# A DLRM tower: row variances from a Gram matrix, feature mixing ahead of the embedding, two samples per interaction product, 16 pieces

**Profile.** One profiled execution on the slowest core, in us unless ns is written; L12 is line 12 of the kernel. 1 busy time (PEld: TensorE's weight loads), 2 busy tenths in 40 slices (PEclk: granted clock), 3 DMA queues, 4 the chain that ended last, 5 costly groups with the idle time before them and its releaser, 6 DMA issues.

```text
span 265.1 us, 5053 instructions
## 1 busy us (share of the span) xinstructions
PE 184.7 (70%) x1804; PEld 134.3 (51%) x1804; DVE 128.7 (49%) x388; ACT 145.7 (55%) x585; POOL 101.8 (38%) x108
## 2 busy tenths in 40 slices
PE   0468302027977496787798698889899799886865
PEld 0346301013246275574556597555698466762363
DVE  5804000013279735969543467954367964683000
ACT  0255001028357856676768657886988797740132
POOL 4877777716172724745474455640000000000000
PEclk9999955556997957759999899999999999997999
DMA  6465112104310100111110001110000000000000
GB/s 163 122 157 171 41 25 64 29 11 113 119 20 10 27 10 17 26 18 22 22 22 16 19 20 23 24 20 0 0 0 2 3 2 1 4 5 3 0 2 0
DMA packets 7765, 8.97 MB, mean 34 GB/s; under 512 B 3617, under 2 KB 4769, under 8 KB 7746
## 3 DMA queue, kind: packets, MB, share of 16 engines
q0 software_dynamic: 3328, 3.41, 6.9%
q1 hardware_dynamic: 4418, 5.31, 6.8%
HBM read 8.59 MB, written 0.00 MB: 32 GB/s over the span
## 4 chain that ended last, share of the span: by engine, by line
PE 46%; issue 20%; ACT 15%; DVE 10%; another core or an unknown queue 8%; ACTq 0%; DVEq 0%
PE pU L324 11%; PE pT L369 10%; DVE zr L568 6%; PE pY L300 5%; PE pZ L315 5%; PE pU L343 3%; ACT yn L440 3%; PE pU L408 3%; ACT junk L456 2%; PE pV L343 2%; PE pU L350 2%; ACT znT L495 1%; PE pU L328 1%; DVE t L579 1%
## 5 line engine op out<-in xcount | busy, mean ns | idle before, releaser
L279 POOL DMA_INDIRECT rows<-in_tables,idx x104 | 101.6, 977 | 74.4 <-PE pY L304 35.6
L369 PE MATMUL pT<-wexp,yn 128*128 128x192 f32 (+4 forms) x256 | 53.7, 347 | 9.1 <-issue 8.0
L369 PEld LDWEIGHTS pT<-wexp,yn 128*128 128x128 f32 x256 | 44.2, 224 | 15.9 <-issue 11.2
L300 PE MATMUL pY<-wsc,rowsT 128*128 128x256 f32 x96 | 37.6, 480 | 17.9 <-issue 15.9
L579 DVE SCALAR_TENSOR_TENSOR t<-pT,cols,bias 128x512 f32<-128x512 f32 x32 | 23.7, 740 | 29.3 <-remote 25.8
L440 ACT ACTIVATE yn<-pY,yrs 128x128 f32<-128x128 f32 x96 | 29.9, 366 | 11.6 <-DVE yrs L555 8.4
L324 PE MATMUL pU<-wg,zr 128*128 128x512 f32 x64 | 32.2, 628 | 3.7 <-DVE zr L568 3.3
L464 ACT COPY rowsT<-pY 128x128 f32<-128x128 f32 x48 | 12.0, 251 | 39.5 <-remote 21.9
L300 PEld LDWEIGHTS pY<-wsc,rowsT 128*128 128x128 f32 x96 | 19.4, 235 | 26.2 <-issue 25.8
L315 PE MATMUL pZ<-T 128*32 128x34 f32 x1024 | 18.8, 204 | 19.8 <-issue 19.7
L568 DVE COPY zr<-zs 32x128 f32<-32x128 f32 x128 | 29.5, 231 | 1.7
(11 more groups left out here) (98 smaller groups left out, 203.2 us busy)
## 6 DMA issues: line engine op xcount, KB each, us to landing
wl_sb<-in_wl SPq DMA_DIRECT2D x4, 512.0 KB
rows<-in_tables,idx POOLq DMA_INDIRECT x104
w_sb<-in_w SPq DMA_DIRECT2D x5, 256.0 KB
dense_sb<-in_dense_t SPq DMA_DIRECT2D x1, 512.0 KB
w_sb<-in_w SPq DMA_DIRECT2D x1, 512.0 KB
z<-zs SPq DMA_DIRECT2D x32, 4.0 KB
wsi_sb<-in_wsi_rows SPq DMA_DIRECT2D x1, 208.0 KB
wd_sb<-in_wd_t SPq DMA_DIRECT2D x1, 128.0 KB
```

The costliest lines, as they stand in the source:

```text
L279: pool.indirect_dma_start(out=rows[:, c // 2, (c % 2) * D:(c % 2 + 1) * D], out_offset=None, in_=tables, in_offset=bass.IndirectOffsetOnAx ...
L300: mm(embedded(j), rowsT[:, j, :], wsc[:], start=True, stop=True).then_inc(y_done, 1)
L369: got = mm(pT[m % 2][:, PJ * (a - SBANK * m):PJ * (z + 1 - SBANK * m)], yn[:, j, c % 2, :], wexp[:, c % TW, a - lo:z + 1 - lo, :], start=f ...
```

**Timings so far.**

- time, median of 3: 217.96 us
- profiled execution, span: 265.1 us
- instructions: 5053
- PE (TensorE matmul) busy: 184.7 us, 70%
- DVE (VectorE) busy: 128.7 us, 49%
- ACT (ScalarE) busy: 145.7 us, 55%
- POOL (GpSimd) busy: 101.8 us, 38%
- chain that ended last: PE 46%, issue 20%, ACT 15%, DVE 10%
- mean granted TensorE clock: 0.884

**Task.**

```python
e = stack([tbl_f[ids[:, f]] for f in range(26)], axis=1)        # 512 x 26 x 64
x = layer_norm(dense_t @ Wd.T, gd, bd)                           # 512 x 128
y = layer_norm(einsum('bnd,ed->bne', e, Ws), gs, bs)             # over the 128 embedded values
y = layer_norm(einsum('bne,pn->bep', y, Wsi), gsi, bsi)          # over the 32 projections
T = concatenate([x[:, None, :], swapaxes(y, 1, 2)], axis=1)      # 512 x 33 x 128
Z = einsum('bnd,bmd->bnm', T, T)[:, TRIL_I, TRIL_J]              # 528 pairs
z = layer_norm(Z @ Wl.T, gl, bl)[:, :384]
h = concatenate([z, dense_t], axis=1)
h = maximum(h @ W_top1 + b_top1, 0)                              # 512 wide
h = maximum(h @ W_top2 + b_top2, 0)                              # 256 wide
y = h @ W_top3
```

**Modification.**

- The first norm needs only a scale per row, since the centring is in the weights. The variance of a row is now r'Gr with the 64x64 Gram matrix G of the centred embedding weights: transposed rows times G on TensorE, times the rows, summed on VectorE. The raw rows are scaled by it and mixed over features in 64 columns (`mix`), and only the mixed sums are embedded (`embed`), 64 rows by 512 columns twice per piece, on top of a bias that ScalarE writes into PSUM beforehand.
- `rows` holds all 104 chunks, so no gather waits for a buffer.
- An interaction product takes two samples (64 by 67 columns), in two column halves of TensorE; each unordered pair of projections is kept once ("folded", with a predicated copy), so the linear layer takes 5 products instead of 9.
- The re-laying out is done by products with slices of the identity (`relay`), with no DMA and no per-quadrant copies.
- The samples are taken in 16 pieces of 32, skewed over the engines in unrolled code (no loop). PSUM has one buffer each of pR, pV, pU, pM (one bank) and pY, pZ (two banks).
- Load order: the linear layer's weights are one load, W_top1 and W_top2 follow the second and third piece's transposes.

In every engine's loop the steps of a block's upper layers (`relaid`, `upper_norm`, `upper_turned`, `first_relu`, `second_relu`, `answered` and so on) stand between those of the pieces, three to four turns of the loop in all.

The diff, cut to its core (`-` before, `+` after):

```diff
-            for k in range(NBLK):
-                for c in range(NC):
-                    if k and c % 2 == 0:
-                        pool.wait_ge(r_done, NPAIR * (k - 1) + c // 2 + 1)
+            for i in range(NPIECE):
+                for n, c in enumerate(piece_chunks(i)):
+                    g = chunk(i, c)
                     pool.indirect_dma_start(
-                        out=rows[:, c // 2, (c % 2) * D:(c % 2 + 1) * D], out_offset=None, in_=tables,
-                        in_offset=bass.IndirectOffsetOnAxis(ap=idx[:, NC * k + c:NC * k + c + 1], axis=0),
+                        out=rows[:, g, :], out_offset=None, in_=tables,
+                        in_offset=bass.IndirectOffsetOnAxis(ap=idx[:, g:g + 1], axis=0),
...
-                    mm(embedded(j), rowsT[:, j, :], wsc[:], start=True, stop=True).then_inc(y_done, 1)
...
+            def weigh(i):
+                pe.wait_ge(r_sb, i + 1)
+                if i >= 1:
+                    pe.wait_ge(v_mul, i)
+                n = len(piece_chunks(i))
+                for j in range(len(gathered[i])):
+                    w = D * min(2, n - 2 * j)
+                    got = mm(pV[:, P * j:P * j + w], rowsT[:, i % 2, P * j:P * (j + 1)], gram[:, P - w:P],
+                             start=True, stop=True)
+                got.then_inc(v_done, 1)
+            def mix(i):
+                pe.wait_ge(r_scaled, i + 1)
+                if i >= 1:
+                    pe.wait_ge(u_sb, i)
+                both = [list(bank_parts(2 * (i % 2) + h)) for h in range(2)]
+                for n in range(len(both[0])):
+                    for h in range(2):
+                        c, k, a, w = both[h][n]
+                        got = mm(pU[D * h:D * (h + 1), PJ * a:PJ * (a + w)], rows[:, chunk(i, c), :],
+                                 wexp[:, c, k:k + w, :], start=n == 0, stop=n == len(both[0]) - 1,
+                                 skip_group_check=True)
+                got.then_inc(u_done, 1)
+            def embed(i):
+                pe.wait_ge(u_sb, i + 1)
+                pe.wait_ge(y_bias, i + 1)
+                for h in range(2):
+                    got = mm(pY[:, 512 * h:512 * (h + 1)], wsg[D * h:D * (h + 1), :], uT[D * h:D * (h + 1), :],
+                             start=False, stop=True, skip_group_check=True)
+                got.then_inc(y_done, 1)
+            def interact(i):
+                pe.wait_ge(t_scaled, i + 1)
+                if i >= 1:
+                    pe.wait_ge(z_fold, i)
...
+                for g in range(NG):
+                    for h in range(2):
+                        t = PS // 2 * i + 2 * g + h
+                        got = mm(pZ[64 * h:64 * h + 64, P * g + LEAD:P * g + GAP], T[:, t, SC:], T[:, t, :],
+                                 start=True, stop=True)
+                got.then_inc(z_done, 1)
+            def relay(k):
+                pe.wait_ge(z_fold, PPB * (k + 1))
...
+                for s in range(4):
+                    for r in range(4):
+                        got = mm(pM[PJ * r:PJ * (r + 1), P * s:P * (s + 1)], ident[:, PJ * s:PJ * (s + 1)],
+                                 zf[:, k % 2, :, 1 + s % 2, QC * r:QC * (r + 1)].rearrange("p g c -> p c g"),
+                                 start=True, stop=True)
+                got.then_inc(m_done, 1)
...
+            for i in range(LAST):                                   # TensorE
+                if i < NPIECE:
+                    turn(i)
+                if 0 <= i - 1 < NPIECE:
...
+                    mix(i - 1)
+                if i < NPIECE:
+                    weigh(i)
+                for k in range(NBLK):
+                    if i == fold_step(k) + 1:
+                        relay(k)
+                    if i == fold_step(k) + 2:
+                        turn_upper(k)
+                    if i == fold_step(k) + 3:
+                        second_layer(k)
+                if 0 <= i - 1 < NPIECE:
...
+                    embed(i - 1)
+                if 0 <= i - 2 < NPIECE:
...
+                    interact(i - 2)
...
+                for k in range(NBLK):
+                    if i == fold_step(k) + 1:
...
+                        linear(k)
+                    if i == fold_step(k) + 2:
...
+                        first_layer(k)
+                    if i == fold_step(k) + 3:
+                        answer(k)
...
+            def biased(i):                                          # ScalarE
+                if i >= 1:
+                    act.wait_ge(t_scaled, i)
+                a.copy(pY[:].rearrange("p (h n) -> p h n", h=2),
+                       bias[:].unsqueeze(1).to_broadcast([P, 2, SB * PJ])).then_inc(y_bias, 1)
+            def squares(i):
+                act.wait_ge(y_done, i + 1)
+                if i >= 1:
+                    act.wait_ge(t_var, i)
+                a.activation(t2[:].rearrange("p s q -> p (s q)"), pY[:], ACT.Square).then_inc(t_sq, 1)
...
+            for i in range(LAST + 1):                               # ScalarE
+                if i < NPIECE:
+                    turned(i)
...
+                if 0 <= i - 1 < NPIECE:
+                    sums(i - 1)
...
+                if i < NPIECE:
+                    row_deviation(i)
...
+                if 0 <= i - 1 < NPIECE:
+                    squares(i - 1)
+                if 0 <= i - 2 < NPIECE:
+                    low_columns(i - 2)
+                if 0 <= i - 1 < NPIECE:
+                    deviation(i - 1)
+                if 1 <= i < NPIECE:
+                    biased(i)
...
+            def row_variance(i):                                    # VectorE
+                m = len(piece_chunks(i))
+                dve.wait_ge(v_done, i + 1)
+                v.tensor_tensor(prod[:, 0:m, :], pV[:, 0:D * m].rearrange("p (c d) -> p c d", d=D), rows_of(i),
+                                ALU.mult).then_inc(v_mul, 1)
...
+                v.tensor_reduce(out=rvar[:, 0:m], in_=prod[:, 0:m, :], op=ALU.add, axis=AX.X).then_inc(r_var, 1)
+            def rows_scaled(i):
...
+                v.tensor_tensor(rows_of(i), rows_of(i), rrs[:, 0:m].unsqueeze(2).to_broadcast([P, m, D]),
+                                ALU.mult).then_inc(r_scaled, 1)
+            def variance(i):
...
+                v.tensor_reduce(out=tvar[:], in_=t2[:], op=ALU.add, axis=AX.X).then_inc(t_var, 1)
+            def scaled(i):
+                dve.wait_ge(t_std, i + 1)
+                v.reciprocal(trs[:], tsd[:]).then_inc(t_inv, 1)
+                dve.wait_ge(t_inv, i + 1)
+                h = PS // 2
+                v.tensor_tensor(T[:, h * i:h * (i + 1), SC:].rearrange("p t (b q) -> p t b q", b=2),
+                                pY[:].rearrange("p (t b q) -> p t b q", b=2, q=PJ),
+                                trs[:].rearrange("p (t b) -> p t b", b=2).unsqueeze(3).to_broadcast([P, h, 2, PJ]),
+                                ALU.mult).then_inc(t_scaled, 1)
...
+            for i in range(LAST + 1):                               # VectorE
+                if i < NPIECE:
+                    row_variance(i)
...
+                if i < NPIECE:
+                    rows_scaled(i)
+                if 0 <= i - 1 < NPIECE:
+                    variance(i - 1)
+                if 0 <= i - 2 < NPIECE:
+                    fold(i - 2)
+                if 0 <= i - 1 < NPIECE:
+                    scaled(i - 1)
```

More of the change, by code:

```diff
@@ L1 @@
-import functools
 from contextlib import ExitStack
@@ L108, in build @@
         xT = sb("xT", [P, B])
[L109 to L126, removed]
+        rows = sb("rows", [P, NBLK * NC, D])
+        rowsT = sb("rowsT", [P, 2, 512])
+        prod = sb("prod", [P, 7, D])
+        rvar = sb("rvar", [P, 7])
+        rsd = sb("rsd", [P, 7])
+        rrs = sb("rrs", [P, 7])
+        uT = sb("uT", [P, 512])
+        t2 = sb("t2", [P, PS, PJ])
+        tvar = sb("tvar", [P, PS])
+        tsd = sb("tsd", [P, PS])
+        trs = sb("trs", [P, PS])
+        T = sb("T", [P, B // 2, NCOL])
+        zf = sb("zf", [P, 2, BG, 3, HC])
+        zr = sb("zr", [P, QC, P])
+        z9 = sb("z9", [P, B])
         ujunk = sb("ujunk", [P, UO])
@@ L194, in embedded @@
[L194 to L237, removed]
+        def fold_step(k):
+            return PPB * k + PPB - 1 + 2
+        LAST = fold_step(NBLK - 1) + 4
+        WL_STEP, S_STEP, ROW_STEP = 2, 3, 4
@@ L239, in samples, with chunk, rows_of, bank_parts @@
+        def chunk(i, c):
+            return TW * (i // 2) + c
+        def rows_of(i):
+            cs = piece_chunks(i)
+            return rows[:, chunk(i, cs[0]):chunk(i, cs[-1]) + 1, :]
+        def bank_parts(m):
+            for c in range(first_chunk(m), last_chunk(m) + 1):
+                lo, hi_ = chunk_samples(c)
+                a, z = max(lo, SB * m), min(hi_, SB * (m + 1) - 1)
+                yield c, a - lo, a - SB * m, z - a + 1
         def samples(k):
-            return bass.ds(k[0] * P + k[1] * P, P)
+            return slice(P * k, P * (k + 1))
```

(101 more changed lines are left out.)

638 lines of the change are left out of this document (285 added, 353 removed).

**After the run.** The changed kernel takes 227.58 us (median of 4, 226.62 to 227.97), the kernel before 218.62 us (4 runs beside it): the ratio is 1.04, with a 95% interval of 1.034 to 1.046. It is 4% slower. Medians and ranges here are of all executions of a kernel, the ratios leave out its slow ones (over 1.5% above its fastest).

A forecast was written before the change was run, and what follows sets the result against it. The chain through the single pY and the gathers were to pace the loop about equally: 20 + 15/4 x 37 = 159, plus 18 and 24, is 201 us profiled; times 218/235 gives 186 us, range 168 to 207.

The forecast's parts named there:

- The forecast's chain: New loop through the single pY: embed, square, reduce, deviation and reciprocal, scale, refill, gaps; some 7.5 us a piece.
- The upper layers: Layers after the pieces of each block: to add 6 to 9 us a block, 24 us for the last block.
- About 46 us a block: Steady loop of the kernel before, in profiled time, set against 37 us a block after the change.
- the factor from profiled to timed microseconds: Last step of the forecast: 201 us profiled times 218/235 gives 186 us.
- the first piece: Start of the changed kernel: first piece at 20 us.
- the tail: After the last piece is turned at 159 us: two and a half pieces (18 us), last block's upper layers (24 us).
- Free gathers: Gathers freed of TensorE: 0.94 + 0.30 us each, 8.1 us a piece, 129 us in all, pacing the loop about equally.
- Two halves of TensorE: 64-row embedding halves side by side would halve 32 us; the mixing products' 64-column halves may overlap too.
- TensorE's sum: TensorE's total work in the changed kernel: between unchanged and 35 us less.
- The removed work: Half the embedding columns per pair, four of nine 512-column products per block (about 16 us), 128 small copies, DRAM relay.
- The slower way that was named: Halves don't overlap, upper layers add in full: 250 us profiled, 232 timed; chance of slower 0.10.

**Why the prediction was wrong.**

186 us (168 to 207) was forecast, 0.82 for faster; the kernel took 227.6 us against 218.6 before.

**The main cause.** The forecast's chain held only the steps that touch pY. In the changed loop ScalarE refills pY with the bias only when the piece before is scaled, and the copy of the next piece's transposed rows stands behind that refill; TensorE then makes the row-variance products and only then the embedding. So the copy (0.5 us) and the products (1.3 us) joined the chain through pY, in each plain piece (one with no upper layers beside it) TensorE stood still for 2.6 us and its clock fell to half for the embedding that followed (2.08 us instead of 1.13); in the piece after it TensorE stood still for 1.9 to 3.0 us once more. With that one copy moved ahead of the refill, nothing else changed, the kernel took 214.4 us, 2% faster than before: 13 us, more than the whole loss of 9.

**The size of a piece.** The forecast had the chain at 7.5 us, with embedding 1.3, square, reduce, root, scale and refill in it; a plain piece took 9.15 us. Each of these was right to within 0.2 us but the embedding; what was missed were steps that have no data to do with pY and are in the chain by the order of their engines alone. With the upper layers of three blocks left out, the loop still took 8.7 us a piece, 34.7 us a block. The upper layers, put at 6 to 9 us a block, came at 8.6. So a block of the steady loop was 43.4 us and not 37, and from the first transposes to those of the last piece (15 pieces, the early ones shorter) it took 157 us, not 139: 18 us.

**The kernel before read off a disturbed profile.** About 46 us a block was taken from a profile whose span was 265 us at a time of 218. In a second profile of the same kernel, with a span of 217.8 us, a block took 39.0 us, with TensorE 90% busy at the full clock. The first profile held nearly that figure too. Its last scalings of blocks 2, 3 and 4 stand at

```profile
155.12 0.69 DVE L550 TENSOR_TENSOR T<-t,trs 128x512 f32<-128x512 f32 x1
...
196.78 0.69 DVE L550 TENSOR_TENSOR T<-t,trs 128x512 f32<-128x512 f32 x1
...
232.94 0.69 DVE L550 TENSOR_TENSOR T<-t,trs 128x512 f32<-128x512 f32 x1
```

so its last two blocks took 41.7 and 36.2 us, against 40.1 and 36.2 in the second; of the 47.3 us between the spans 37.9 had been lost by the end of block 1 and 7.8 in block 2. The gain that was to come from 46 to 37 was 39 to 37 at best. The same error made the last step of the sum wrong, the factor from profiled to timed microseconds: a profile without disturbance shows none (226.2 against 227.6 us for the changed kernel), so multiplying by 218/235 took off 15 us that nothing stood behind. Left at 201 it would still have been 27 us too low.

**The sum.** 186 + 15 for the factor + 18 for the longer pieces + 2 for the first piece (21.7 against 20 us) + 5 for the tail (47 against 42 us) is 226, the measured span.

**Free gathers.** The gathers were to pace the new loop about as much as the chain does. Their own pace of 0.94 + 0.30 us held, and they ended at 137 us, but the last piece's rows were transposed only at 179 us: they paced nothing. That TensorE had held them up before was wrong as well: they ended at 135 us in the kernel before, and GpSimd waited 35.6 us for transposes in the disturbed profile, 0.9 us in the other, and the kernel before with a buffer for every gather took 218.9 us, the same as without.

**What was right.** Two halves of TensorE do work side by side: 16 mixing passes of 64 to 192 columns take 1.25 us, and four passes of 64 rows by 512 columns 1.13 us, where two full ones take 1.02. TensorE's sum stayed within the forecast of "unchanged to 35 us less", at the poor end (170.5 us busy against 172.4), in part because some of it ran at half clock (granted clock 0.902 on average, against 0.945). The removed work was real, and in the wrong place: VectorE and ScalarE, which the change relieved by 22 and 53 us, limited nothing by their busy time. The order of a few of ScalarE's steps did. Of the 9.15 us of a plain piece 5.6 us are steps of ScalarE and VectorE and 3.4 us products. The Trainium skill, TensorEngine Tiling (Array Packing), PSUM Bottleneck, says that packing speeds up TensorE but not the evacuation of PSUM. The trace agrees: the four embedding passes in halves take 1.13 us at the full clock, the three passes over pY in PSUM (refill, square and scaling) 3.3 us.

**The slower way that was named** (232 us, by pieces of 9.5 us) came near the time for other reasons: it had the halves not overlapping, and they do. What made the piece 9.15 us was the order and the clock.

**Where TensorE does bind.** With both copies ahead of the refill (the transposed rows and the mixed sums), a plain piece took 6.6 us, but those beside the linear and the first network layer 12.5 and 13.0 us, even with the waits of the upper layers moved out of the embedding's way (213.9 us); TensorE was busy for 10.4 and 11.0 us of them. Spreading the products over more turns took it to 208.2, and taking the third block's one turn earlier to 206.3 us (ratio to the kernel before 0.940, 0.935 to 0.945). So the redesign is worth 6% once its copies come first and its upper layers are spread. The low clock is a part of the loss of its own: 66 products that nothing reads, put into the idle stretches of six pieces of the changed kernel, took it from 227.6 to 222.2 us. What remains open: what the low clock costs in the pieces and the tail without such products, and whether a second pY would give more, as no run had one.

**What to carry to other kernels.**

When a loop has one buffer for its longest-lived result, write down for every engine the steps in program order, and follow the loop through the order as well as through the data: a 0.5 us copy that needed nothing from the buffer cost 13 us of 228, because it stood behind a refill that did. The Trainium skill, Perfetto Trace Analysis, Optimization Strategy, says that the same gap repeating on the engine that should be saturated can mean too few buffers; here it repeated, 2.6 us in every plain piece, and an order was enough: with the copy moved these waits fell from 25.4 to 2.9 us in all. And before a profile is used as the base of a difference, hold its span against the timed runs: one that is 22% longer is no base to take differences from.

**What the runs showed of the hardware.**

- Work with no purpose can pay: 66 added products in TensorE's idle stretches took 5.4 us off (227.6 to 222.2 us). In the plain pieces the clock stayed at 2.4 GHz where it had fallen to 1.2 GHz, and the embedding took 1.13 us instead of 2.08.
- One execution in a profile can be 47 us longer than the others, with all engines but GpSimd nearly idle for 7 to 15 us at a time (from 28 to 43 us TensorE was busy for 0.9 us), and the same program shows nothing of it the next time (265.1 and 217.8 us). All other profiles here had a span within 2% of the median time of their own kernel.
